# Another order of steps within the second attention's period, on all four engines

### What does this kernel compute?

```python
def _L1_attn_ref(x, W_Q, b_Q, W_K, b_K, W_V, b_V, W_O, b_O):    # 16 heads of 128
    Q = jnp.einsum('btc,ncd->btnd', x, W_Q) + b_Q
    K = jnp.einsum('btc,ncd->btnd', x, W_K) + b_K
    V = jnp.einsum('btc,ncd->btnd', x, W_V) + b_V
    Q, K = _apply_rope(Q, cos, sin), _apply_rope(K, cos, sin)
    scores = jnp.einsum('bqnd,bknd->bnqk', Q, K) / math.sqrt(d_head)
    scores = jnp.where(causal[None, None], scores, -jnp.inf)
    probs = jax.nn.softmax(scores, axis=-1)
    z = jnp.einsum('bnqk,bknd->bqnd', probs, V)
    return jnp.einsum('bqnd,ndm->bqm', z, W_O) + b_O
x = x + _L1_attn_ref(_layernorm(x), ...)
```

### Which lines change?

Nothing is computed in another way and no instruction is added or dropped: the steps of the loops of GpSimd, ScalarE, VectorE and TensorE stand in another order, with other offsets of heads. On VectorE the two additions of the rotation (`turn_head`) stand directly behind the second sine product of the same head, where they stood at the start of the next step; the four normalisations stood together at the start of a step and are now set between other work, the last of them at the start of the next step. On GpSimd both cosine products stand together, and the two weight splits around them. On TensorE the fourth transposition (`transposes(s - 3, 3)`) stands ahead of `values(s - 3, 1)` and `outputs`, and `scores(s - 1, 0)` ahead of `project(s, 1)`. ScalarE follows suit.

```diff
--- before.py
+++ after.py
@@ -1283,10 +1283,10 @@
                 c_low_head(pool, h, half)
 
         for s in range(H1 + 2):
+            prepare_low(s, 0)
             cos_part(s - 2, 0)
+            cos_part(s - 2, 1)
             prepare_low(s, 1)
-            cos_part(s - 2, 1)
-            prepare_low(s, 0)
             if s == 3:
                 pool.wait_ge(c_xn_ready, NT)
                 pool.tensor_tensor(xres[:], xres[:], c_bo[:].unsqueeze(1).to_broadcast([P, NT, D]),
@@ -1347,23 +1347,23 @@
             raw_head(0, j, first=True)
         high_v(0)
         c_high_xT(act, 2)
-        for s in range(H1 + 8):
-            high_pT(s - 7, 0)
-            high_z(s - 8)
-            if s - 5 >= 1:
-                high_v(s - 5)
-            high_pT(s - 7, 1)
+        for s in range(H1 + 6):
+            high_pT(s - 5, 0)
+            exps(s - 4, 1)
+            high_z(s - 6)
+            high_pT(s - 5, 1)
+            if s - 3 >= 1:
+                high_v(s - 3)
+            exps(s - 4, 2)
+            high_pT(s - 5, 2)
             prepare_high(s)
-            high_pT(s - 7, 2)
-            exps(s - 6, 3)
-            raw_head(s - 4, 0)
-            exps(s - 6, 2)
-            raw_head(s - 4, 1)
-            high_pT(s - 7, 3)
-            exps(s - 5, 1)
-            exps(s - 5, 0)
-            if D_SPLIT_AT <= s - 4 < D_SPLIT_AT + len(SPLIT_D):
-                d_high_weights(act, s - 4 - D_SPLIT_AT)
+            exps(s - 4, 3)
+            raw_head(s - 2, 0)
+            high_pT(s - 5, 3)
+            exps(s - 3, 0)
+            raw_head(s - 2, 1)
+            if D_SPLIT_AT <= s - 2 < D_SPLIT_AT + len(SPLIT_D):
+                d_high_weights(act, s - 2 - D_SPLIT_AT)
 
     def c_vector(dve, chain):
         crossed, inverted = {}, {}
@@ -1436,29 +1436,29 @@
         turn_head(0, 1, first=True)
         low_v(0)
         for s in range(H1 + 3):
-            turn_head(s - 1, 0)
-            invert(s - 2, 3)
-            turn_head(s - 1, 1)
-            normalize(s - 2, 0)
             normalize(s - 2, 3)
-            invert(s - 2, 2)
-            normalize(s - 2, 1)
-            normalize(s - 2, 2)
+            maxima(s - 1, 0)
+            low_pT(s - 3, 3)
             maxima(s - 1, 1)
-            low_pT(s - 3, 3)
-            maxima(s - 1, 0)
+            invert(s - 1, 0)
             cross_part(s, 0)
-            invert(s - 1, 0)
+            low_pT(s - 2, 0)
+            maxima(s - 1, 2)
+            low_z(s - 3)
             invert(s - 1, 1)
-            low_pT(s - 2, 0)
-            low_z(s - 3)
+            low_pT(s - 2, 1)
             if s >= 1:
                 low_v(s)
             maxima(s - 1, 3)
-            low_pT(s - 2, 1)
-            maxima(s - 1, 2)
+            cross_part(s, 1)
+            turn_head(s, 0)
+            turn_head(s, 1)
+            invert(s - 1, 2)
+            normalize(s - 1, 1)
             low_pT(s - 2, 2)
-            cross_part(s, 1)
+            invert(s - 1, 3)
+            normalize(s - 1, 0)
+            normalize(s - 1, 2)
         dve.wait_ge(c_res_ready, 1)
 
     def c_consts(dve, chain):
@@ -1597,20 +1597,20 @@
                 last.then_inc(o_done, 1)
 
         for s in range(H1 + 4):
+            scores(s - 2, 2)
+            transposes(s - 3, 1)
             if s - 1 >= 1:
                 c_project_v(pe, s - 1)
-            transposes(s - 3, 1)
             scores(s - 2, 3)
-            scores(s - 2, 2)
             transposes(s - 3, 2)
+            values(s - 3, 0)
+            transposes(s - 3, 3)
             project(s, 0)
-            values(s - 3, 0)
+            values(s - 3, 1)
             outputs(s - 4)
-            values(s - 3, 1)
+            scores(s - 1, 0)
             project(s, 1)
-            transposes(s - 3, 3)
             scores(s - 1, 1)
-            scores(s - 1, 0)
             values(s - 3, 2)
             transposes(s - 2, 0)
             values(s - 3, 3)
```

### What does the profiler show before the change?

How to read it: one execution, slowest core, us unless ns; L and a number is a source line. 1 busy time by engine, 2 the same in 40 slices (tenths; PEclk the granted TensorE clock), 3 DMA queues, 4 the chain that set the end, 5 groups by cost and what they waited for, 6 DMA issues and landing times.

```text
span 416.0 us, 7019 instructions; the slowest of 8 cores (406.1 to 416.0 us)
## 1 busy us (share of the span) xinstructions
PE 340.1 (82%) x2310; PEld 281.7 (68%) x2310; DVE 330.7 (80%) x804; ACT 224.6 (54%) x541; POOL 161.1 (39%) x141
## 2 busy tenths in 40 slices
PE   0300877769999969979679999999999999988996
PEld 0100654547788969866567888888888888675886
DVE  2899698576684854766988999999999989866786
ACT  2183789757634514236535666666655655653642
POOL 1399950000000304225353555445555533430354
PEclk9999999699999969968978999999999999999999
DMA  6699300000000000292121222612222222000001
GB/s 142 223 320 336 77 2 2 1 2 2 0 2 2 1 2 1 65 344 62 40 50 27 50 53 50 239 42 50 53 50 53 51 53 50 2 2 1 0 2 51
DMA packets 10947, 26.54 MB, mean 64 GB/s; under 512 B 2328, under 2 KB 3744, under 8 KB 10272
## 3 DMA queue, kind: packets, MB, share of 16 engines
q1 hardware_dynamic: 10912, 26.10, 21.7%
HBM read 17.71 MB, written 0.52 MB: 44 GB/s over the span
## 4 chain that ended last, share of the span: by engine, by line
PE 54%; DVE 30%; ACT 7%; issue 6%; DMA 2%; DVEq 0%; ACTq 0%
PE bank L1482 10%; PE bank L1546 7%; PE bank L1574 6%; PE bank L1519 5%; PE bank L1591 5%; PE bank L1085 4%; PE bank L1561 4%; PE bank L1113 3%; DVE c_probs L1418 3%; DVE a_nmax L664 3%; PE bank L1904 2%; ACT a_probs L593 2%; DMA xres<-x 2%; DVE ln_rstd L143 1%; DVE a_k_pad L648 1%
## 5 line engine op out<-in xcount | busy, mean ns | idle before, releaser
L1239 POOL TENSOR_TENSOR c_w_lo<-c_w_raw,c_high 128x512 fp32r<-128x512 f32 x32 | 45.7, 1434 | 99.1 <-ACT c_high L1233 99.1
L1276 POOL TENSOR_TENSOR c_turn<-c_raw,cosT 128x512 f32<-128x512 f32 (+2 forms) x34 | 47.0, 1384 | 94.3 <-DVE c_qkT L1393 66.0
L1418 DVE TENSOR_SCALAR c_probs<-c_probs,c_rsum 128x128 f32<-128x128 f32 (+1 forms) x64 | 52.4, 860 | 0.0
L1306 ACT ACTIVATE c_raw<-bank,c_bias 128x512 f32<-128x512 f32 (+2 forms) x34 | 22.5, 663 | 49.9 <-PE bank L1482 49.8
L1482 PE MATMUL bank<-c_xT,c_high 128*128 128x512 f32 (+2 forms) x144 | 46.0, 404 | 2.4 <-ACT c_raw L1306 1.7
L1546 PE MATMUL bank<-c_qkT 128*128 128x256 f32 (+3 forms) x128 | 44.9, 460 | 0.7 <-DVE c_qkT L1393 0.7
L1574 PE MATMUL bank<-c_pT,c_v 128*128 128x512 f32 (+2 forms) x192 | 42.9, 335 | 0.8 <-DVE c_zT L1429 0.5
L593 ACT ACTIVATE a_probs<-bank,a_nmax 128x128 f16<-128x128 f32 (+1 forms) x64 | 33.3, 527 | 14.0 <-DVE a_nmax L664 13.5
L1323 ACT ACTIVATE c_probs<-bank,c_nmax 128x256 f32<-128x256 f32 (+1 forms) x64 | 33.3, 522 | 13.1 <-DVE c_nmax L1406 12.9
L1406 DVE TENSOR_REDUCE c_nmax<-bank 128x1 f32<-128x256 f32 (+1 forms) x64 | 30.7, 483 | 8.2 <-PE bank L1548 8.2
L1423 DVE TENSOR_TENSOR c_pT<-bank,c_pT 128x512 fp32r<-128x512 f32 (+1 forms) x64 | 30.7, 480 | 7.7 <-ACT c_pT L1331 7.5
(11 more groups left out here) (238 smaller groups left out, 929.5 us busy)
## 6 DMA issues: line engine op xcount, KB each, us to landing
c_w_raw<-in_c SPq DMA_DIRECT2D x2, 4096.0 KB, 23.1
c_cross<-c_raw SPq DMA_DIRECT2D x60, 128.0 KB, 2.3
b_gu_raw<-in_b SPq DMA_DIRECT2D x2, 1408.0 KB, 15.5
b_dn_raw<-in_b SPq DMA_DIRECT2D x1, 1664.0 KB, 21.8
d_up_raw<-in_d SPq DMA_DIRECT2D x1, 1024.0 KB, 5.7
d_dn_raw<-in_d SPq DMA_DIRECT2D x1, 1024.0 KB, 7.6
xres<-x SPq DMA_DIRECT2D x1, 512.0 KB, 6.7
out<-xres SPq DMA_DIRECT2D x4, 128.0 KB, 1.8
```

What stands on the lines that cost most here:

```text
L1239: pool.tensor_tensor(head_low(h)[:, cols], head_raw(h)[:, cols], head_high(h)[:, cols].bitcast(F32), ALU.subtract).then_inc(w_lo, 1)
L1276: pool.tensor_tensor(turn[:, j, cols], raw[:, h % 2, j, cols], cosT[:, cols], ALU.mult).then_inc((first_cos if first else qk_cos)[j], 1)
L1418: dve.tensor_scalar(pr, pr, c_rsum[:, h % 2, i:i + 1], None, ALU.mult).then_inc(c_probs_ready[i], 1)
```

### What were the times without the change?

| | us |
|---|---|
| time, median of 3 runs (range) | 416.1 (415.6 to 416.87) |
| the profiled execution's own time | 417.69 |
| its span in the profile, slowest core (all cores) | 416.0 (406.1 to 416.0) |
| TensorE busy over the span | 340.1 (82%) |
| VectorE busy over the span | 330.7 (80%) |
| ScalarE busy | 224.6 (54%) |
| GpSimd busy | 161.1 (39%) |
| chain that ended last: TensorE / VectorE / ScalarE | 54% / 30% / 7% |

### What was expected?

TensorE was taken to bound the steady part, busy for all 11.18 us of a period, so gains lay at the ends: 416.1 - 1.5 (filling) - 0.3 (emptying) = 414.3 us, range 410.8 to 418.6 us.

### Faster or slower?

| | before | after |
|---|---|---|
| time, median of 6 runs each, us (range) | 416.36 (415.6 to 417.15) | 410.85 (409.59 to 413.03) |
| the profiled execution's own time, its span | 417.69, 416.0 | 411.08, 409.4 |
| normalised input ready to first output product | 45.6 | 40.2 |
| from there to the last Q/K projection | 126.2 | 126.3 |
| from there to the statistics of the next norm | 28.2 | 27.4 |

A forecast was written before the change was run, and what follows sets the result against it.

The forecast's parts named there:

- The steady part: Second attention's repeating periods: TensorE busy for all 11.18 us, matmuls unaltered, so 11.18 us a period expected again.
- The feared wait in each period: Steady periods: a tight wait missed, 0.3 us in each of twelve, giving 419.1 us; chance of slower 0.25.
- an excess of 6.1 us: Pipeline filling: three normalisation pairs on VectorE at 2.6 us beside GpSimd, against 0.59 us with GpSimd still.
- the quarter: Pipeline filling: only 1.5 us of the 6.1 us won, as GpSimd still has work just behind the additions.
- The emptying: Pipeline's end: TensorE's 0.66 us wait for the last transposition goes; half counted, 0.3 us, as another wait may replace it.

### Why was the prediction right, and one term too small?

The main cause: while the pipeline fills, VectorE's four normalisations of a head ran beside GpSimd and took 5.4 us for 1.3 us of work; TensorE waited 3 us for them, twice, and then ran at half its clock for a while (on seven of the eight cores both times, on the slowest only the second time). The new order takes GpSimd away from most of them, and the fill, from the normalised input to the first output product, shrinks from 45.6 to 40.2 us (medians over the cores), which is nearly the whole gain of 5.5 us. What shows it are two runs in which GpSimd's work in this attention was cut to 16 columns: the order of before then fills in 36.6 us and the new one in 37.2, and 0.6 us is what the later place of the output product in the new step accounts for. So without GpSimd there is no gain in the fill. Over the whole kernel the new order stayed 3.2 us ahead even so, most of it in the emptying (26.4 against 28.7 us), and why is not shown.

The direction and the mechanism were forecast rightly, the size was not: 1.8 us were forecast and 5.5 measured, and 410.85 us lies only just inside the range of 410.8 to 418.6. That it lies inside is in part luck.

Point by point:

- The steady part was to take 11.18 us a period again. It took 11.16 us, and 126.3 us against 126.2 for all of it. That the two are equal is partly an accident: on the three cores with no late swap it was 125.5 to 125.6 us, and five cores lost 0.7 to 2.2 us in one period behind a late DMA (the exchange of the halves of Q or K), which happened to one core before. It wasn't free, either. With TensorE's loop alone put back the kernel took 462.39 us; with only one projection moved to a later place in the kernel before, each period took 11.94 us because TensorE waited for ScalarE's copies, and the gain of 6.8 us in the fill became a loss, 418.08 us. The feared wait in each period is real for half-made changes, and the other engines' new orders are what goes with it. Which of these orders is needed was not tried one by one.
- That the fill gives back only a quarter of an excess of 6.1 us, 1.5 us, is the step that failed, in size: it gave 5.4 us. The mechanism, normalisations slow beside GpSimd, was the right one. Three things were wrong in the sum. First, the excess: it counted three slow pairs of normalisations, and the chain of before has four, two for each of two heads. With the fourth the pairs take 10.4 us, 8.1 more than four at 0.59:

```profile
198.85 2.55 DVE c_probs L1418 x2
```

  Second, the quarter: it took for granted that GpSimd's backlog would still fall behind the additions of the rotation. In fact the second cosine product has no input then, as its projection now stands behind one of the first scores on TensorE, and GpSimd rests 2.82 us. Additions and normalisations of a head went from 6.73 to 4.65 us. Third, the clock, for which the sum had no term: the wait of 3 us was followed by a stretch at 1.2 GHz, in which the V projection took 2.67 us in place of 1.47. With dummy products put into the two waits of the kernel before, and nothing else changed, the time was 413.95 us and the fill 2.5 us shorter by the median. Where the clock had not already fallen earlier, in the projection of head 0, it was about 4 us shorter (41.2 us against 45.1 to 45.8), and the changed kernel's fill on such cores is 38.8 us. So by the medians nearly half of the gain in the fill is clock, and by like cores more than half; the rest is VectorE's shorter path. The slow V projection stood in the trace, in the same chain as the normalisations.
- The emptying was to give 0.3 us, as the last transposition is copied ahead of time. This stretch went from 28.2 to 27.4 us, of which 0.45 us is only the projection's later place in the step, from which it is measured; about 0.35 us is left, as forecast. The wait of 0.66 us ahead of the last values is gone from the chain.
- On VectorE the change does two things: it sets the additions directly behind the products by the sines and spreads the normalisations out. The spread isn't what wins: with the four normalisations put together again the kernel took 409.75 us. Nor is GpSimd's own order: with it alone put back, 409.11 us. What fits all runs is that the second projection comes late: in the kernel before that one edit shortened the fill to 38.8 us. That edit also made the first scores come earlier, and the two were not separated; the additions' new place was not tried alone.

What the runs show of VectorE beside GpSimd, the Trainium skill states in GPSIMD Engine Reference, section Specifications: the two engines share their interfaces to SBUF, and what contends is a VectorE instruction in a mode that uses two ports, or one with two inputs in SBUF. The traces agree in both kinds: a normalisation of 128 columns took 1.32 us beside GpSimd and 0.26 us alone, an addition of two SBUF tiles 2.37 us for two in place of 1.28; and an instruction with one input in PSUM kept its time beside GpSimd, 0.42 us against 0.41. That the normalisation can be of the first kind is in the Trainium skill, VectorE: DVE Perf Modes, section The perf-mode tier table, where `tensor_scalar` on fp32 in SBUF may run at twice the rate and `tensor_tensor` may not; here 512 columns took 0.47 us and 0.68 us.

### What carries over to other kernels?

Where a VectorE group has a mean far above its clean size (860 ns here against 0.26 to 0.47 us), look what GpSimd does at that time and what released it: the same semaphore may start both, and then an input that comes later is worth more than an instruction moved. A stage that TensorE saturates hides this cost, and the filling of the pipeline pays it, with the clock on top; so look at the filling by itself, and price a TensorE wait with the slow matmuls that follow it. Move one engine's step only with those of the engines that serve it: one projection moved alone won 6.8 us in the fill and lost about 8.5 us over the steady periods. And look at every core before splitting up a gain by medians: here an early fall of the clock and a late DMA, each on some cores only, hid about 1 us and 0.7 us of it.

### What was new about the hardware?

- A short VectorE instruction beside GpSimd isn't slowed in proportion: it ends about when GpSimd's instruction does (two pairs ended at 208.98 and 211.58 us, the GpSimd operations beside them at 208.70 and 211.37). 128 columns went from 0.26 to 1.32 us and 512 columns from 0.47 to 1.51 us, each near one GpSimd operation of 1.28 to 1.67 us. So the count of normalisations that meet GpSimd matters, not their columns. GpSimd pays less: 1.28 to 1.72 us.
- TensorE, once back at work after a wait of 3.0 us, stayed at 1.2 GHz (granted clock 0.50 from 212 to 216 us) although it was busy all that time; after the change a wait of 1.95 us was followed by 0.61 (196 to 200 us), and one of 1.08 us left the clock at 1.00 (all on core 1).
- The last wait alone doesn't tell whether the clock falls. In the kernel before, a wait of 3.21 us was followed by a V projection of 2.25 us on core 1 and of 1.43 us on core 2; in the changed kernel a wait of 1.5 us in the same place was followed by the half clock on core 1 (0.50 from 180 to 184 us) and by the full clock on core 4 (1.00 from 178 to 182 us).
